# Scan kernel with interleaved work: the order lists of every engine and of the transfers laid out anew

**Trace summary.** One profiled execution on the slowest core, in us unless ns is written; L12 is line 12 of the kernel. 1 busy time (PEld: TensorE's weight loads), 2 busy tenths in 40 slices (PEclk: granted clock), 3 DMA queues, 4 the chain that ended last, 5 costly groups with the idle time before them and its releaser, 6 DMA issues.

```text
span 231.8 us, 2781 instructions; the slowest of 8 cores (228.6 to 231.8 us)
## 1 busy us (share of the span) xinstructions
PE 179.1 (77%) x776; PEld 86.5 (37%) x776; DVE 192.2 (83%) x261; ACT 168.5 (73%) x288; POOL 133.4 (58%) x66
## 2 busy tenths in 40 slices
PE   0678994577949979696294499389559999989994
PEld 0455431333424435243131243234124535445553
DVE  2683499999899999979999999999999999505451
ACT  2135889998489898979993994959996666674640
POOL 1000001999789656858878557587769999850000
PEclk9995999589988999799678559979977999999999
DMA  5920059914995597293729809905970061042000
GB/s 91 265 53 0 33 93 223 205 32 98 196 216 105 124 237 168 25 214 89 169 69 203 205 0 192 203 5 54 199 146 0 5 107 27 6 100 65 0 17 17
DMA packets 18952, 24.68 MB, mean 106 GB/s; under 512 B 2446, under 2 KB 18298, under 8 KB 18938
## 3 DMA queue, kind: packets, MB, share of 16 engines
q1 hardware_dynamic: 18794, 24.48, 51.8%
q10 hardware_dynamic: 144, 0.03, 0.1%
HBM read 22.36 MB, written 2.15 MB: 106 GB/s over the span
## 4 chain that ended last, share of the span: by engine, by line
DVE 28%; issue 23%; PE 21%; POOL 11%; DMA 9%; ACT 4%; SPq 2%; POOLq 0%; DVEq 0%; ACTq 0%
DVE states L1062 16%; PE ps_job L558 14%; POOL states L1145 8%; DVE ps_b L1048 8%; DMA bcrep<-bc_scratch 5%; PE ps_b L558 4%; PE ps_du L558 4%; DMA x_or_prod<-in_x 3%; SPq L509 1%; POOL x_or_prod L1128 1%; ACT L745 1%; POOL x_or_prod L1113 1%; DVE h L910 1%; DMA delta_scratch<-delta 1%; ACT dec L883 1%
## 5 line engine op out<-in xcount | busy, mean ns | idle before, releaser
L1145 POOL TENSOR_TENSOR states<-states,bcrep 128x1500 f32<-128x1500 f32 (+1 forms) x32 | 106.0, 3321 | 26.0 <-DVE states L1062 25.9
L1062 DVE TENSOR_TENSOR_SCAN states<-dec,ps_b 128x750 f32<-128x750 f32 x64 | 106.6, 1702 | 0.0
L883 ACT ACTIVATE dec<-drep,decay 128x374 f32<-128x374 f32 x112 | 57.2, 593 | 4.8 <-DMA drep<-delta_scratch 4.4
L1048 DVE TENSOR_TENSOR ps_b<-ps_du,bcrep 128x750 f32<-128x750 f32 x64 | 57.2, 934 | 0.5 <-DMA bcrep<-bc_scratch 0.3
L558 PE MATMUL ps_du<-du,w_sel_d 128*128 128x375 f32 x64 | 30.6, 572 | 22.1 <-DVE ps_b L1048 21.7
L745 ACT ACT_TABLE_LOAD x35 | 44.9, 1283 | 1.3 <-PEq L1164 0.7
L558 PE MATMUL ps_job<-eun,w_w 128*128 128x375 f32 x50 | 23.8, 586 | 7.0 <-ACT x_or_prod L751 3.5
L558 PEld LDWEIGHTS ps_du<-du,w_sel_d 128*128 128x128 f32 x64 | 12.0, 213 | 36.9 <-issue 32.8
L558 PE MATMUL ps_job<-states,w_sum_n 128*32 128x375 f32 x256 | 23.8, 515 | 1.4 <-POOL states L1145 1.4
L1117 POOL TENSOR_TENSOR un<-cen,sq 128x377 f32<-128x377 f32 x3 | 2.9, 979 | 37.4 <-ACT sq L791 37.4
L751 ACT ACTIVATE hidden<-ps_job,w_cols 128x375 f32<-128x375 f32 x25 | 13.6, 574 | 10.8 <-PE ps_job L558 10.5
(11 more groups left out here) (136 smaller groups left out, 223.6 us busy)
## 6 DMA issues: line engine op xcount, KB each, us to landing
bcrep<-bc_scratch SPq DMA_DIRECT2D x28, 375.0 KB, 9.0
drep<-delta_scratch SPq DMA_DIRECT2D x28, 187.5 KB, 6.1
spread_w<-bc_scratch SPq DMA_DIRECT2D x6, 375.0 KB, 6.8
delta_scratch<-delta SPq DMA_DIRECT2D x7, 187.5 KB, 2.4
x_or_prod<-in_x SPq DMA_DIRECT2D x2, 375.0 KB, 5.8
bcrep<-bc_scratch SPq DMA_DIRECT2D x4, 187.5 KB, 5.6
w_w<-in_w SPq DMA_DIRECT2D x1, 512.0 KB, 10.2
bc_scratch<-bc SPq DMA_DIRECT2D x8, 46.9 KB, 3.9
```

What stands on the lines that cost most here:

```text
L883: ins = act.activation(dec[:, step % DEC_SLOTS, k * T + 1:k * T + T], drep[:, n % 2, g, seg(r)], ACT.Exp, scale=decay[:, 1, at:at + 1])
L1048: v.tensor_tensor(ps_b[:, part].rearrange("p (a b) -> p a b", b=T), ps_du[:, step % 2, 0:T].unsqueeze(1).to_broadcast([P, NG // 2, T]), bc ...
L1062: v.tensor_tensor_scan(states[:, step % ST_SLOTS].rearrange(flat)[:, part][:, order], dec[:, step % DEC_SLOTS, r + i * half:r + i * half + ...
L1145: g.tensor_tensor(states[:, step % ST_SLOTS, part], states[:, step % ST_SLOTS, part], bcrep[:, n % 2, 1, part], ALU.mult)\
```

**Starting point.**

| | before |
|---|---|
| time, median of 2 runs | 233.15 us (232.74 to 233.55) |
| time of the profiled execution | 234.44 us |
| its span on the slowest core | 231.8 us (the cores: 228.6 to 231.8) |
| VectorE busy | 192.2 us, 83% |
| TensorE busy | 179.1 us, 77% |
| ScalarE busy | 168.5 us, 73% |
| GpSimd busy | 133.4 us, 58% |
| mean granted TensorE clock of that core | 0.890 |
| bytes moved | 24.68 MB, mean 106 GB/s |

**Computes.**

```python
# convolution, clip norm, PReLU
yn = (y - mean) * lax.rsqrt(var + EPS) * gamma + beta
h = jnp.where(yn > 0, yn, alpha * yn)
# one direction of the Mamba block
x, z = xz[..., :d_in], xz[..., d_in:]
x = jax.nn.silu(conv(x) + conv_b)
delta = jax.nn.softplus(dt @ dt_w.T + dt_b)
h_t = jnp.exp(dt_t[:, :, None] * A) * h_t + (dt_t * u_t)[:, :, None] * B_t[:, None, :]
y_t = jnp.einsum('bdn,bn->bd', h_t, C_t)
y = (y + x * D) * jax.nn.silu(z)
h = h + (fwd + bwd) * 0.5
# experts
hid = jax.nn.gelu(xf @ w1 + bb1, approximate=False)
acc = acc + we[:, None] * (hid @ w2 + bb2)
```

**Change tried.** Only the lists are changed; no instruction is added to the scan, the projections or the experts. TensorE has 13 warming matmuls ahead of the steps in place of 12. Its `mean 1` stands ahead of one of them and not behind it, and VectorE takes `mean 1` ahead of `un 0`. The loads of the expert weights w1 and w2 stand first among the later transfers, not in the middle. `write delta 3` stands behind the reads of unit 2. ScalarE makes the decays of step 2 last of the four. `sum 1` of TensorE is beside step 8 and not 9, and the gates 1, 2, 4, 5 and 6 of VectorE have new places. GpSimd does `du` 5 to 7 later. In the tail TensorE has three `hid` matmuls of clip 2 between `sum 7` and `out 3`, not four.

```diff
 BEFORE = {
-    'pe': [('warm', 385), ('warm', 352), ('warm', 312), ('warm', 423), ('mean', 0), ('warm', 495), ('gvar', 0),
-        ('warm', 395), ('warm', 361), ('warm', 489), ('warm', 463), ('warm', 473), ('warm', 467), ('cen', 0),
-        ('wdt',), ('var', 0), ('warm', 344), ('mean', 1), ('gvar', 1), ('x', 0), ('x', 1), ('brep', 0), ('dt', 1)],
-    'act': [('conv', 0), ('gvar', 0), ('conv', 1), ('cen', 0), ('var', 0), ('wdt',), ('gvar', 1), ('x', 0), ('x', 1),
-        ('dt', 1), ('dt', 0), ('bc', 0), ('spread', 0), ('spread', 2), ('cen', 1), ('spread', 1), ('spread', 3),
-        ('var', 1)],
+    'pe': [('warm', 521), ('warm', 533), ('warm', 352), ('warm', 312), ('mean', 0), ('warm', 513), ('gvar', 0),
+        ('warm', 517), ('warm', 467), ('warm', 507), ('warm', 385), ('warm', 525), ('cen', 0), ('wdt',), ('var', 0),
+        ('warm', 529), ('warm', 531), ('mean', 1), ('warm', 344), ('gvar', 1), ('x', 0), ('x', 1), ('brep', 3),
+        ('brep', 0), ('dt', 1), ('dt', 0), ('bc', 0), ('brep', 1)],
+    'act': [('conv', 0), ('gvar', 0), ('conv', 1), ('cen', 0), ('wdt',), ('var', 0), ('gvar', 1), ('x', 0), ('x', 1),
+        ('dt', 1), ('dt', 0), ('bc', 0), ('spread', 0), ('cen', 1), ('spread', 1), ('spread', 3), ('var', 1),
+        ('spread', 2)],
     'pool': [('un', 1), ('skip', 0)],
-    'dve': [('conv', 0), ('conv_w', 1), ('mean', 0), ('prelu', 0), ('conv', 1), ('conv_w', 0), ('un', 0), ('mean', 1),
-        ('brep', 0), ('prelu', 1), ('brep', 3), ('brep', 1), ('du', 0), ('brep', 2), ('du', 1)],
+    'dve': [('conv', 0), ('mean', 0), ('conv_w', 0), ('prelu', 0), ('conv', 1), ('mean', 1), ('un', 0), ('conv_w', 1),
+        ('prelu', 1), ('brep', 3), ('brep', 0), ('du', 0), ('brep', 1), ('brep', 2), ('du', 1)],
 }
 BESIDE = {
     'pe': {
-        8: [('x', 5), ('x', 4), ('z', 7), ('z', 5), ('bc', 2), ('z', 1), ('dt', 4)],
-        9: [('sum', 1)],
-        10: [('x', 6), ('z', 6), ('out', 0), ('z', 4)],
-        12: [('evar', 0), ('x', 7), ('z', 3), ('sum', 2), ('dt', 6), ('hid', 0, 3)],
+        8: [('z', 5), ('dt', 4), ('sum', 1)],
+        9: [('out', 0), ('x', 6)],
+        12: [('evar', 0), ('z', 3), ('x', 7), ('sum', 2), ('dt', 5)],
...
-        31: [('late',), ('sum', 7), ('trans', 2), ('hid', 2, 4), ('hid', 2, 2), ('hid', 2, 5), ('hid', 2, 7),
+        31: [('exp', 1, 2), ('late',), ('sum', 7), ('trans', 2), ('hid', 2, 2), ('hid', 2, 4), ('hid', 2, 5),
...
     'pool': {
-        12: [('du', 4)],
-        13: [('du', 5)],
-        14: [('du', 6)],
-        16: [('du', 7)],
-        21: [('eun', 1)],
+        11: [('du', 4), ('eun', 0)],
+        14: [('du', 5)],
+        19: [('eun', 1), ('du', 6)],
+        24: [('du', 7)],
...
     'dve': {
         (6, 0): [('gate', 0)],
-        (10, 1): [('gate', 1)],
-        (13, 1): [('gate', 2)],
+        (9, 3): [('gate', 1)],
+        (13, 2): [('gate', 2)],
...
-        (30, 1): [('gate', 6)],
+        (30, 0): [('gate', 6)],
...
-DMAS = [('write delta', 1), ('write bc', 1), ('write bc', 0), ('read delta', 1), ('read bc', 0), ('read bc', 1),
-    ('write delta', 2), ('write delta', 3), ('write bc', 2), ('read delta', 2), ('read bc', 2), ('write bc', 3),
-    ('read delta', 3), ('read bc', 3), ('load', 'w1'), ('write delta', 4), ('write bc', 4), ('read delta', 4),
+DMAS = [('load', 'w2'), ('load', 'w1'), ('write delta', 1), ('write bc', 0), ('write bc', 1), ('read delta', 1),
+    ('read bc', 0), ('read bc', 1), ('write delta', 2), ('write bc', 3), ('write bc', 2), ('read delta', 2),
+    ('read bc', 2), ('write delta', 3), ('read delta', 3), ('read bc', 3), ('write bc', 4), ('write delta', 4),
...
```

More of the change, by code:

```diff
@@ L90 @@
-        10: [('x', 6), ('z', 6), ('out', 0), ('z', 4)],
-        12: [('evar', 0), ('x', 7), ('z', 3), ('sum', 2), ('dt', 6), ('hid', 0, 3)],
-        13: [('dt', 7), ('bc', 3), ('dt', 5)],
-        14: [('logit', 0), ('hid', 0, 0), ('hid', 0, 2)],
+        0: [('brep', 2), ('spread', 0), ('du', 0), ('du', 1), ('cen', 1), ('spread', 1), ('var', 1), ('spread', 3),
+            ('spread', 2)],
+        3: [('x', 2), ('x', 3), ('dt', 2), ('cen', 2), ('bc', 1)],
+        4: [('z', 2), ('z', 0), ('dt', 3), ('var', 2), ('cen', 3)],
@@ L94 @@
+        5: [('sum', 0), ('wo',)],
+        6: [('var', 3)],
+        7: [('z', 1), ('x', 4), ('x', 5)],
+        8: [('z', 5), ('dt', 4), ('sum', 1)],
+        9: [('out', 0), ('x', 6)],
+        10: [('z', 4), ('bc', 2)],
+        11: [('z', 6), ('z', 7)],
+        12: [('evar', 0), ('z', 3), ('x', 7), ('sum', 2), ('dt', 5)],
+        13: [('dt', 6), ('hid', 0, 2)],
+        14: [('hid', 0, 3)],
+        15: [('logit', 0), ('hid', 0, 1), ('hid', 0, 0)],
+        16: [('dt', 7), ('bc', 3)],
         17: [('sum', 3)],
-        19: [('hid', 0, 5)],
@@ L96 @@
-        20: [('hid', 0, 4), ('out', 1)],
+        18: [('out', 1), ('hid', 0, 5)],
         21: [('sum', 4)],
[L98 to L104, removed]
@@ L105 @@
-        30: [('exp', 1, 1), ('exp', 1, 0), ('exp', 1, 3), ('logit', 2), ('hid', 2, 3), ('hid', 2, 6), ('hid', 2, 1),
-            ('exp', 1, 2), ('hid', 2, 0)],
-        31: [('late',), ('sum', 7), ('trans', 2), ('hid', 2, 4), ('hid', 2, 2), ('hid', 2, 5), ('hid', 2, 7),
-            ('out', 3), ('evar', 3), ('base', 1), ('exp', 2, 0), ('exp', 2, 1), ('exp', 2, 2), ('logit', 3),
-            ('hid', 3, 5), ('hid', 3, 2), ('hid', 3, 1), ('hid', 3, 4), ('hid', 3, 0), ('hid', 3, 3), ('exp', 2, 3),
-            ('trans', 3), ('exp', 3, 1), ('exp', 3, 0), ('spr', 3, 1), ('base', 2), ('spr', 3, 0), ('exp', 3, 2),
+        22: [('evar', 1)],
@@ new lines @@
+        23: [('hid', 0, 4), ('hid', 0, 7), ('exp', 0, 2), ('hid', 0, 6), ('hid', 1, 5), ('trans', 0), ('exp', 0, 0),
+            ('logit', 1)],
+        25: [('sum', 5), ('exp', 0, 1), ('hid', 1, 3)],
+        26: [('hid', 1, 4), ('exp', 0, 3), ('hid', 1, 0), ('hid', 1, 2)],
+        27: [('out', 2), ('hid', 1, 6), ('hid', 1, 7), ('hid', 1, 1)],
+        28: [('base', 0), ('trans', 1)],
+        29: [('evar', 2), ('sum', 6), ('exp', 1, 3)],
+        30: [('exp', 1, 1), ('hid', 2, 7), ('logit', 2), ('hid', 2, 6), ('exp', 1, 0), ('hid', 2, 1), ('hid', 2, 3),
+            ('hid', 2, 0)],
@@ L111 @@
+        31: [('exp', 1, 2), ('late',), ('sum', 7), ('trans', 2), ('hid', 2, 2), ('hid', 2, 4), ('hid', 2, 5),
+            ('out', 3), ('evar', 3), ('base', 1), ('exp', 2, 2), ('exp', 2, 0), ('exp', 2, 1), ('logit', 3),
+            ('hid', 3, 3), ('hid', 3, 5), ('hid', 3, 4), ('hid', 3, 2), ('hid', 3, 1), ('hid', 3, 0), ('exp', 2, 3),
+            ('exp', 3, 1), ('trans', 3), ('base', 2), ('spr', 3, 1), ('spr', 3, 0), ('exp', 3, 2), ('exp', 3, 0),
             ('spr', 3, 2), ('hid', 3, 6), ('hid', 3, 7), ('spr', 3, 3), ('exp', 3, 3), ('base', 3)],
@@ L113 @@
     'act': {
-        3: [('x', 3), ('x', 2), ('dt', 2), ('bc', 1), ('dt', 3), ('cen', 3), ('z', 0), ('z', 2), ('cen', 2),
+        3: [('x', 2), ('x', 3), ('dt', 2), ('bc', 1), ('cen', 2), ('z', 2), ('z', 0), ('dt', 3), ('cen', 3),
             ('var', 2)],
[L116 to L124, removed]
-        23: [('exp', 0, 0)],
[L126 to L134, removed]
+        5: [('wo',)],
+        6: [('var', 3), ('z', 1), ('x', 5), ('x', 4), ('z', 5), ('dt', 4)],
@@ new lines @@
+        8: [('out', 0), ('x', 6), ('z', 4), ('bc', 2), ('z', 6), ('z', 3), ('z', 7), ('evar', 0)],
+        10: [('x', 7), ('dt', 6), ('dt', 5)],
+        11: [('hid', 0, 2), ('hid', 0, 3)],
+        12: [('hid', 0, 0), ('hid', 0, 1)],
+        16: [('exps', 0), ('dt', 7), ('bc', 3)],
+        19: [('out', 1), ('hid', 0, 5)],
+        20: [('evar', 1)],
+        21: [('hid', 0, 4), ('exp', 0, 2), ('hid', 0, 7), ('hid', 0, 6), ('hid', 1, 5), ('trans', 0)],
+        23: [('exp', 0, 0)],
+        25: [('exp', 0, 1)],
@@ new lines @@
+        26: [('exps', 1), ('hid', 1, 3), ('hid', 1, 4), ('exp', 0, 3)],
+        27: [('hid', 1, 2)],
+        29: [('hid', 1, 0)],
+        30: [('out', 2), ('hid', 1, 6), ('hid', 1, 7), ('hid', 1, 1), ('trans', 1), ('result', 0), ('evar', 2),
+            ('exp', 1, 1), ('exp', 1, 3), ('hid', 2, 7), ('hid', 2, 6), ('exp', 1, 0), ('hid', 2, 1), ('hid', 2, 3),
+            ('hid', 2, 0), ('exps', 2), ('exp', 1, 2)],
+        31: [('trans', 2), ('hid', 2, 2), ('hid', 2, 5), ('hid', 2, 4), ('out', 3), ('evar', 3), ('result', 1),
+            ('exps', 3), ('hid', 3, 2), ('hid', 3, 3), ('hid', 3, 5), ('hid', 3, 4), ('hid', 3, 1), ('hid', 3, 0),
+            ('trans', 3), ('spr', 3, 1), ('result', 2), ('spr', 3, 0), ('spr', 3, 2), ('hid', 3, 6), ('hid', 3, 7),
+            ('spr', 3, 3), ('result', 3)],
@@ L135 @@
     },
     'pool': {
-        0: [('skip', 1)],
-        5: [('du', 2), ('du', 3), ('un', 2), ('un', 3)],
-        11: [('eun', 0)],
-        12: [('du', 4)],
-        13: [('du', 5)],
-        14: [('du', 6)],
-        16: [('du', 7)],
-        21: [('eun', 1)],
-        25: [('prod', 0, 1), ('prod', 0, 3), ('prod', 0, 0), ('prod', 0, 2), ('gather', 0, 0), ('gather', 0, 1),
+        3: [('skip', 1), ('un', 2)],
```

(61 more changed lines are left out.)

**After the run.** The kernel now needs 1.1% less time.

| | before | after |
|---|---|---|
| median of the timed runs | 233.33 us (10 runs) | 230.93 us (11 runs) |
| ratio after to before | 1 | 0.989, 95% interval 0.9861 to 0.9918 |
| mean span of a core, timed runs | 229.4 us | 226.8 us |
| VectorE busy | 192.2 us | 192.1 us |
| TensorE busy | 179.1 us | 179.4 us |

The change made the kernel 1.1% faster, about 2.6 us (0.011 x 233.3). In the profiled execution of the kernel after, the cores of one die took 225.8 to 230.9 us and those of the other 225.4 to 227.1 us, so its lines are read here on core 6 of the quicker die, span 225.4 us, beside the same core before, span 228.6 us. The spans in the table are means over the eight cores of the runs that the comparison uses; those of before come from the runs beside four of the experiments.

The account below looks back on a forecast made before the run. The prediction took VectorE to bound the kernel behind the head, TensorE setting the pace in head and tail. Its terms, 1.2 - 0.9 + 0.6 + 0.75, gave about 1.7 us less: 231.4 us, range 228.6 to 234.2 us.

Parts of the forecast that it names:

- The bound: Behind the head VectorE sets the time, with drives 57.2 and scans 106.6 us; only its waits, head and tail can give.
- Gate 2, 1.2 us: In the steps, VectorE's 1.25 us wait for its sum goes when the gate stands one scan later: 1.2 us less.
- Gate 6, 0.9 us given back: In the steps, gate 6 moves ahead of a 0.93 us drive; if GpSimd releases its sum no sooner, about 0.9 us lost.
- The head, 0.6 us gained: In the head, the first unit's products start about 0.6 us sooner, with the second pair's mean taken ahead.
- another 1.3 us that could go: In the head, the first unit's 8 matmuls took 4.43 us, not 3.1; better-placed warming matmuls could save another 1.3 us.
- The tail, 0.75 us gained: In the tail, one expert matmul fewer stands before the last output product: 0.75 us less.
- The slower rival: TensorE stands at sum 1, step 10's input comes late, likewise at other sums: 4 x 1.25 us lost, 236.5 us; no own chance.

**Why the prediction was right in its time and wrong in three of its four terms.**

**The main cause of the measured outcome.** The kernel became 1.1% faster (ratio 0.989) because VectorE, which bounds the 32 steps, no longer stands still in them. On core 6 the stage from the first drive to the end of the last scan went from 166.7 to 162.9 us, with the same scans and drives. Four waits of 0.64, 1.47, 0.84 and 0.31 us are gone; head (21.6 us) and tail (34.3 us) stayed the same. Runs support this and bound it. Putting off just the four entries that waited shortened the stage by 2 to 2.8 us on six of eight cores, but the kernel took 0.998 of the time before, since two cores then waited 0.9 and 2.4 us for a transfer. With the new transfer order alone it took 1.000, with both 0.993 (0.989 to 0.997). So ending the waits is worth most of the gain, once a transfer is not late in their place. But those runs end three of the four waits by other moves than the change does. Of the change's own moves only the new place of gate 2 was run alone, by putting it back (0.996, with an interval of 0.9925 to 1.0002); that ScalarE's and TensorE's new lists end the waits at gate 0, at the gating operation and at gate 6 is read from the traces. How the last 0.4% divides between the lists of TensorE, ScalarE and GpSimd stays open: no run took them one at a time.

**The bound.** The prediction said that VectorE fills the steps, that the scans and drives cost the same after, and that only its waits, the head and the tail can give. That was right: the scans were 106.6 us busy before and 106.8 after. From it I concluded that earlier loads of the expert weights and other orders on ScalarE or GpSimd win next to nothing behind the head. For the new transfer order alone that held (1.000). For ScalarE it did not: its softmax exponential of clip 1 had followed its input by 6.1 us and now follows it by 0.2 us, and a wait of VectorE of 0.41 to 1.18 us on the eight cores is gone with it (0.84 us on core 6). An engine that is not the bound still sets when the bounding one may go on.

**Gate 2, 1.2 us.** The term was right in size: the wait was 1.20 to 1.48 us on the cores before and is gone after. I put it down to the place of the gate, one scan later, and the place does suffice: with only four entries of VectorE put off, three cores had as slow a sum as before, 4.42 us, and did not wait at the gate. What I did not foresee is that the wait also goes without it. The sum took 4.42 us before at a mean granted clock of 0.61 and 2.74 us after at 1.00 (core 6), and with the gate put back to its old place in the changed kernel only three of eight cores waited again, those with a sum of 3.55 to 3.79 us. The Trainium skill, "TensorE: Matmul & The Clock Gate", Part 1, says that the array's clock has two levels, 1.2 and 2.4 GHz, that the lower one is the default, and that activity releases the higher one. The trace agrees: the granted clock fell to 0.50 in this kernel behind stretches in which TensorE was partly idle (busy 0.98 of 3 us in one on core 6).

**A gate and a gating operation that I did not count.** Gate 0 waited 0.64 us for its sum, and an operation of the gating of clip 1 waited 0.84 us for ScalarE's exponential (core 6). Both waits are gone, 1.5 us, and neither was in my sum, though both stood in the trace before. The failing step was to take the gates that the diff moves for all the waits that it can change. Both keep their places; it is their results that come sooner. The sum of gate 0 starts 0.6 us sooner behind the first drive, since TensorE stands 0.27 and not 1.33 us for ScalarE in front of it, and the exponential has moved to the front of ScalarE's list for its steps.

**Gate 6, 0.9 us given back.** This term missed. I took it that GpSimd releases the sum no sooner. It did: relative to the start of step 28, GpSimd ended step 27's states at 8.54 us before and at 6.89 us after, on core 6. In front of them it had stood 0.85 and 1.84 us for results of ScalarE before, and not after. On cores 4 to 7 there is no wait, a gain of 0.3 us on core 6; on cores 1 to 3 it is 0.6 us, against 0.3 us or less before.

**The head, 0.6 us gained.** This term missed. The products of the first unit began 12.4 us behind the first instruction of the convolution on VectorE in both kernels (18.42 - 6.05 us before, 19.04 - 6.65 us after, core 6): VectorE now does the small mean operations ahead of the normalised rows that the products need, and the products wait for those. Still, putting the old head back cost time: the ratio was 0.9947 (0.9925 to 0.9969), against 0.989 (0.9861 to 0.9918). The profile of that run has heads as short as those of the change and a longer stage, with waits of 0.66 and 0.59 us for TensorE late in the steps (core 6), at a granted clock of 0.50 to 0.55 ahead of them. Why the head should do this 140 us later is not shown. The 4.43 us of the first unit's 8 matmuls, from which the prediction drew another 1.3 us that could go, were those of one core at a granted clock of 0.62; on the other seven they took 2.76 us before already.

**The tail, 0.75 us gained.** This term missed: one matmul fewer did stand before the last output product, and that product ended 0.4 us sooner after the last scan, but the tail stayed at 34.3 us on core 6. What I overlooked was that gating operations of clip 2 went from VectorE's steps into the tail. A softmax exponential of ScalarE waits for them, and the result that stands behind it in ScalarE's list was taken 1.1 us later. GpSimd's sum of clip 1 came 1.1 us later with it, and ScalarE stood 0.95 us for that sum. Swapping the two on ScalarE made the tail 0.6 us shorter.

**The sum.** Forecast were 1.7 us less; measured are 2.6 us. That these lie close is in part luck. For the stage of the steps the forecast was 0.3 us (1.2 - 0.9), and measured were 3.8 us on core 6: 1.5 us were not counted, 1.2 us were wrongly charged at gate 6, and 0.3 us came on top at gate 2. Against this stand 1.35 us of head and tail that did not come, and the slowest core, which sets the time and does not gain what core 6 does.

The slower rival was that TensorE stands at sum 1 while GpSimd is still weighting and makes step 10 late. In the changed kernel TensorE did stand there, 1.2 to 1.9 us on seven cores and 3.2 us on one, but no core of VectorE waited at step 10's drive. It is real, though: with gate 2 put back, two cores stood 0.8 us at gate 1 and 0.7 us at the drive of step 10, and gate 2 comes only after these. Their TensorE had stood 3.3 and 2.9 us at sum 1, which then took 5.23 us in place of 2.74 us.

**What to carry to other kernels.**

In a schedule bound by one engine, list every wait of that engine in the bounded stage before costing a new order, and not only those at the lines that the diff moves; then ask for each what comes second, since removing a wait uncovers the next late producer, and on eight cores the slowest decides. Give a result of TensorE the slack of its slow clock, not of its fast one, where a waiting engine is the bound: here 32 matmuls took 2.7 us or up to 5.2 us. And when operations move out of a busy stage into the tail, look at what else stands behind them in each engine's order.

**What the runs showed of the hardware that I had not expected.**

The same kernel had different patterns of TensorE's clock on different cores of one execution. In the change, cores 4 to 7 had a stage of 162.87 to 162.89 us, since VectorE never waits in it there, and three others 164.3 to 164.7 us with the same two waits. Equal stages do not mean equal clocks: the sum of unit 2 took 3.6 us on cores 4 and 5 and 2.7 us on cores 6 and 7, and the slack in front of its gate hid the difference. The clock before the late drive shows what TensorE did before it fell. Windows of 3 us in the kernel before, core 6 (columns as for the windows above):

```profile
160.00:163.00 3.00, 1.73 (x8) 0.49 (x6) 3.00 (x7) 3.00 (x7) 1.72 (x1) 1.00 1.09 205
163.00:166.00 3.00, 0.98 (x3) 0.50 (x2) 3.00 (x5) 2.98 (x6) 2.15 (x2) 0.65 1.08 205
166.00:169.00 3.00, 1.80 (x3) 0.50 (x2) 2.95 (x9) 2.97 (x5) 1.16 (x2) 0.50 0.50 92
```

TensorE worked 1.73 and then 0.98 of 3 us, and the clock went from 1.00 to 0.50. In the head, the 8 matmuls of the first unit took 4.43 us on core 2 of the kernel before, at a mean granted clock of 0.62, and 2.76 us on core 6 at 1.00. The head of that core 2 was 23.4 us long, those of the other seven 21.2 to 22.8 us. One to three cores with a head of 23.4 to 24.9 us were found in seven of the eight profiled executions.

The Trainium skill, "TensorE: Matmul & The Clock Gate", Part 1, warns that how many matmuls run slow varies from run to run for the same kernel. The runs here agree: over the nine runs of the change that the ratio uses, the mean granted clock of a core lay between 0.884 and 0.937. It varied from core to core of one execution as well.
